# Gate and up projections of an eight-core adaLN block: three groups of 512, 512 and 384 columns in two alternating banks instead of four of 352

## The edit

The gate and up columns of a tile are made in three groups: 512 gate columns, 512 up columns, and the remaining 192 gate and 192 up columns together in one group of 384. Groups go in turn to banks 4 and 5, counted on over the tiles. The first part of `hh` is thus 512 columns wide and the second 192, in ScalarE's and VectorE's work too. All order lists but their very ends are new; among other things the two `hold` entries stand earlier, `stats:0:0` comes ahead of `w_fit:0:0` on GpSimd, and the `w_turn` units of the weights move.

```diff
     "gpsimd": """
-        w_fit:0:0 stats:0:0 w_fit:0:1 w_fill:0:0 w_fit:0:2 w_fill:0:1 set_rows project_qk:0:0 project_qk:0:1 w_fit:0:3
...
+        stats:0:0 w_fit:0:0 w_fit:0:1 w_fill:0:0 w_fill:0:1 w_fit:0:2 set_rows project_qk:0:0 project_qk:0:1 w_fit:0:3
...
     "tensor": """
-        set_c set_qk turn_h:0:0 set_qk_row set_rows project_qk:0:0 project_qk:0:1 project_qk:0:2 set_v project_qk:0:3
-        set_bv states:0:0 w_turn:0:0 fold_v:0:0 w_turn:0:1 turn_r:0:0 attend:0:0 attend:0:1 project_o:0:0 project_o:0:1
-        project_o:0:2 project_o:0:3 turn_h:1:0 w_turn:0:2 hold:0:0 w_turn:0:3 project_qk:1:0 project_qk:1:1
-        project_qk:1:2 project_qk:1:3 hold:0:1 w_turn:0:4 states:1:0 w_turn:0:5 fold_v:1:0 turn_tail:-:0.0 turn_r:1:0
...
+        set_c set_qk turn_h:0:0 hold:0:0 set_qk_row set_rows hold:0:1 project_qk:0:0 project_qk:0:1 project_qk:0:2
+        project_qk:0:3 set_v states:0:0 set_bv fold_v:0:0 w_turn:0:0 w_turn:0:1 turn_r:0:0 attend:0:0 attend:0:1
+        w_turn:0:2 project_o:0:0 project_o:0:1 project_o:0:2 project_o:0:3 w_turn:0:3 turn_h:1:0 w_turn:0:4 w_turn:0:5
+        project_qk:1:0 project_qk:1:1 project_qk:1:2 project_qk:1:3 states:1:0 fold_v:1:0 turn_tail:-:0.0 turn_r:1:0
...
-    HALF = I // 2
+    WIDE = 512
+    REST = I - WIDE
...
-        sg = sb("sg", [P, 2, HALF])
+        sg = sb("sg", [P, I])
...
-        g_bank, u_bank, q_bank, d_bank = bank[4], bank[5], bank[6], bank[7]
+        gu_bank, q_bank, d_bank = [bank[4], bank[5]], bank[6], bank[7]
...
+        def part(h):
+            return slice(WIDE, I) if h else slice(0, WIDE)
+
+        def gu_group(b, t, g):
+
+            return gu_bank[(3 * (b * T + t) + g) % 2]
...
-                reached(act, "gate_mm", b, 2 * T, n)
+                if h == 0:
+                    reached(act, "gate_mm", b, T, t)
+                else:
+                    reached(act, "up_mm", b, 2 * T, n)
                 reached(act, "hh_ready", b, 2 * T, n, 2)
-                act.activation(sg[:, h], g_bank[:, 0:HALF], ACT.Silu).then_inc(S["sg_ready"], 1)
+                gate = gu_group(b, t, 2)[:, 0:REST] if h else gu_group(b, t, 0)[:]
+                act.activation(sg[:, part(h)], gate, ACT.Silu).then_inc(S["sg_ready"], 1)
...
-                dve.tensor_tensor(hh[:, t % 2, h * HALF:(h + 1) * HALF], sg[:, h], u_bank[:, 0:HALF],
-                                  ALU.mult).then_inc(S["hh_ready"], 1)
+                up = gu_group(b, t, 2)[:, REST:2 * REST] if h else gu_group(b, t, 1)[:]
+                dve.tensor_tensor(hh[:, t % 2, part(h)], sg[:, part(h)], up, ALU.mult).then_inc(S["hh_ready"], 1)
...
+            def into(b, t, g):
+
+                out_, cols = gu_group(b, t, g)[:], slice(g * I, g * I + WIDE)
+                w, pick = wgu, lambda k: (slice(None), k, cols)
+                if g == 2:
+                    out_ = out_[:, 0:2 * REST].rearrange("p (g f) -> p g f", g=2)
+                    w = [a[:].rearrange("p k (g f) -> p k g f", g=2) for a in wgu]
+                    pick = lambda k: (slice(None), k, slice(None), slice(WIDE, I))
+                pairs = []
+                for k in range(KC):
+                    pairs += three(tailT, w, (slice(None), t % 2, k), pick(k))
+                return group(out_, pairs)
+
             def gate_up(b, th_):
...
-                for at, bank_, read, made in ((h * HALF, g_bank, "sg_ready", "gate_mm"),
-                                              (I + h * HALF, u_bank, "hh_ready", "up_mm")):
-                    reached(pe, read, b, 2 * T, n, 1)
-                    pairs = []
-                    for k in range(KC):
-                        pairs += three(tailT, wgu, (slice(None), t % 2, k), (slice(None), k, slice(at, at + HALF)))
-                    group(bank_[:, 0:HALF], pairs).then_inc(S[made], 1)
+                if h == 0:
+                    reached(pe, "hh_ready", b, 2 * T, n, 2)
+                    into(b, t, 0).then_inc(S["gate_mm"], 1)
+                    reached(pe, "hh_ready", b, 2 * T, n, 1)
+                    into(b, t, 1).then_inc(S["up_mm"], 1)
+                else:
+                    reached(pe, "sg_ready", b, 2 * T, 2 * t)
+                    into(b, t, 2).then_inc(S["up_mm"], 1)
```

More of the change, by code:

```diff
@@ L37 @@
     "sync": """
-        store_rows spread:0:0 shift:0:3 spread:1:0 spread_gb shift:1:3 spread:2:0 shift:2:3 residual:0:1 spread:3:0
-        residual:0:3 residual:1:1 residual:1:3 residual:2:3 residual:2:1 residual:3:2 residual:3:1 residual:3:3""",
+        store_rows spread:0:0 shift:0:3 spread:1:0 spread_gb shift:1:3 spread:2:0 shift:2:3 spread:3:0 residual:0:3
+        residual:0:1 residual:1:1 residual:1:3 residual:2:3 residual:2:1 residual:3:2 residual:3:1 residual:3:3""",
     "gpsimd": """
-        w_fit:0:0 stats:0:0 w_fit:0:1 w_fill:0:0 w_fit:0:2 w_fill:0:1 set_rows project_qk:0:0 project_qk:0:1 w_fit:0:3
+        stats:0:0 w_fit:0:0 w_fit:0:1 w_fill:0:0 w_fill:0:1 w_fit:0:2 set_rows project_qk:0:0 project_qk:0:1 w_fit:0:3
@@ L42 @@
         project_qk:0:2 project_qk:0:3 shift:0:0 shift:0:1 shift:0:2 shift:0:3 w_fill:0:2 w_fill:0:3 stats:1:0
[L43 to L56, removed]
@@ L57 @@
-        h_fit:3:3.1 h_fill:3:3.0 h_fill:3:3.1 residual:3:1 residual:3:2 residual:3:3""",
-    "scalar": """
[L59 to L83, removed]
@@ new lines @@
+        y_stats:0:0 shift:1:0 shift:1:1 y_stats:0:1 shift:1:2 x1_stats:0:0 shift:1:3 modulate:0:0 project_qk:1:0
+        project_qk:1:1 modulate:0:1 project_qk:1:2 project_qk:1:3 x_fit:0:0 x1_stats:0:1 x_fill:0:0 modulate:0:2
+        x_fit:0:1 modulate:0:3 x_fill:0:1 x_fit:0:2 stats:2:0 x_fill:0:2 h_fit:0:0.- x_fit:0:3 y_stats:1:0 h_fill:0:0.-
+        y_stats:1:1 shift:2:0 shift:2:1 shift:2:2 x_fill:0:3 shift:2:3 x1_stats:1:0 h_fit:0:1.- project_qk:2:0
+        modulate:1:0 project_qk:2:1 modulate:1:1 h_fill:0:1.- residual:0:0 x_fit:1:1 project_qk:2:2 project_qk:2:3
@@ new lines @@
+        x1_stats:1:1 stats:3:0 modulate:1:2 modulate:1:3 x_fill:1:1 h_fit:0:2.- x_fit:1:3 residual:0:1 h_fill:0:2.-
+        h_fit:0:3.- y_stats:2:0 h_fill:0:3.- y_stats:2:1 shift:3:0 x1_stats:2:0 x_fill:1:3 shift:3:1 residual:0:2
+        modulate:2:0 modulate:2:1 h_fit:1:0.- project_qk:3:0 x1_stats:2:1 h_fill:1:0.- project_qk:3:1 modulate:2:2
+        h_fit:1:1.- residual:0:3 x_fit:2:1 modulate:2:3 shift:3:2 h_fill:1:1.- project_qk:3:2 residual:1:0
+        project_qk:3:3 h_fit:1:2.- x_fill:2:1 residual:1:1 h_fill:1:2.- shift:3:3 x_fit:2:3 h_fit:1:3.- h_fill:1:3.-
@@ new lines @@
+        h_fit:2:0.- x_fill:2:3 y_stats:3:0 h_fill:2:0.- y_stats:3:1 x1_stats:3:0 modulate:3:0 modulate:3:1 h_fit:2:1.-
+        residual:1:2 x_fit:3:1 x1_stats:3:1 h_fill:2:1.- modulate:3:2 h_fit:2:2.- residual:1:3 modulate:3:3 h_fill:2:2.-
+        x_fill:3:1 residual:2:0 residual:2:1 h_fit:2:3.- h_fill:2:3.- x_fit:3:3 residual:2:2 h_fit:3:0.- x_fill:3:3
+        h_fill:3:0.- residual:2:3 h_fit:3:1.- h_fill:3:1.- h_fit:3:2.- residual:3:0 h_fill:3:2.- h_fit:3:3.0 h_fit:3:3.1
+        h_fill:3:3.0 h_fill:3:3.1 residual:3:1 residual:3:2 residual:3:3""",
@@ new lines @@
+    "scalar": """
+        set_c stats_join:0:0 w_size:0:0 norm:0:0 norm:0:1 norm:0:2 norm:0:3 set_qk w_size:0:1 turn_h:0:0 set_rows
+        split_rows w_size:0:2 project_qk:0:0 project_qk:0:1 project_qk:0:2 project_qk:0:3 set_v w_size:0:3 spread_r:0:0
+        fold_v:0:0 w_turn:0:0 turn_r:0:0 w_turn:0:1 w_turn:0:2 stats_join:1:0 norm:1:0 y_join:0:0 norm:1:1 norm:1:2
+        norm:1:3 w_turn:0:3 y_join:0:1 turn_h:1:0 w_turn:0:4 x1_join:0:0 modulate:0:0 project_qk:1:0 x1_join:0:1
+        project_qk:1:1 modulate:0:1 keep:0:0 project_qk:1:2 project_qk:1:3 x_size:0:0 modulate:0:2 spread_r:1:0
+        fold_v:1:0 turn_tail:-:0.0 modulate:0:3 w_turn:0:5 turn_r:1:0 x_size:0:1 gate_up:0:0.0 x_size:0:2 stats_join:2:0
+        gate_up:0:0.1 turn_tail:-:0.1 norm:2:0 h_size:0:0.- norm:2:1 norm:2:2 norm:2:3 y_join:1:0 x_size:0:3 turn_h:2:0
+        y_join:1:1 gate_up:0:1.0 gate_up:0:1.1 project_qk:2:0 x1_join:1:0 turn_tail:0.0:0.2 turn_hidden:0:0
+        project_qk:2:1 project_qk:2:2 modulate:1:0 modulate:1:1 h_size:0:1.- project_qk:2:3 gate_up:0:2.0
+        turn_tail:0.1:0.3 turn_hidden:0:1 x_size:1:1 x1_join:1:1 gate_up:0:2.1 keep_late:0:0 stats_join:3:0 fold_v:2:0
+        modulate:1:2 modulate:1:3 gate_up:0:3.0 spread_r:2:0 gate_up:0:3.1 turn_r:2:0 h_size:0:2.- norm:3:0 norm:3:1
+        norm:3:2 keep:1:0 y_join:2:0 x_size:1:3 norm:3:3 h_size:0:3.- turn_tail:0.2:1.0 turn_hidden:0:2 turn_h:3:0
+        gate_up:1:0.0 y_join:2:1 x1_join:2:0 gate_up:1:0.1 turn_tail:0.3:1.1 modulate:2:0 modulate:2:1 project_qk:3:0
+        project_qk:3:1 turn_hidden:0:3 x1_join:2:1 gate_up:1:1.0 h_size:1:0.- modulate:2:2 gate_up:1:1.1 project_qk:3:2
+        modulate:2:3 project_qk:3:3 turn_tail:1.0:1.2 h_size:1:1.- keep_late:1:0 x_size:2:1 gate_up:1:2.0
+        turn_hidden:1:0 gate_up:1:2.1 turn_hidden:1:1 turn_tail:1.1:1.3 h_size:1:2.- fold_v:3:0 gate_up:1:3.0
```

(82 more changed lines are left out.)

47 lines of the change are left out of this document (6 added, 41 removed).

## The computation

```python
mod = (silu(c) @ wmod).reshape(32, 6, 1, 256)      # sa, ca, ga, sb, cb, gb
h = layernorm(x) * (1 + ca) + sa                   # x: 32 x 512 x 256
x = x + ga * attention(h)                          # linear attention, 16 heads, own layer norm
h = layernorm(x) * (1 + cb) + sb

def fp4_linear(x, w):                              # blocks of 16 along the last axis
    return fp4_quant_dequant(x) @ fp4_quant_dequant(w).T

gate, up = fp4_linear(h, w_gate), fp4_linear(h, w_up)   # 256 -> 704 each
x = x + gb * fp4_linear(silu(gate) * up, w_down)        # 704 -> 256
```

## Where the time went without the edit

| | |
|---|---|
| time, median of 3 runs | 254.31 us |
| time of the profiled execution | 254.67 us |
| span of its slowest core (core 4) | 252.9 us |
| spans of all cores | 250.3 to 252.9 us |
| TensorE matmul (PE) busy | 238.4 us, 94% |
| VectorE (DVE) busy | 201.7 us, 80% |
| GpSimd (POOL) busy | 168.8 us, 67% |
| ScalarE (ACT) busy | 125.6 us, 50% |
| PE busy from 80 to 120 us | 40.00 of 40.00 us |
| PE busy from 240 us to the end | 8.69 of 12.90 us |

### Profiler output for the unedited kernel

The page is one execution under the profiler, slowest core; times in us unless marked ns, Lnnn a source line. Parts: engine busy times, 40 slices in busy tenths (PEclk is TensorE's granted clock), DMA queues, the critical chain, the costliest instruction groups (busy, mean ns, idle before and its releaser), DMA issues. The chain is left out here.

```text
span 252.9 us, 4495 instructions; the slowest of 8 cores (250.3 to 252.9 us)
## 1 busy us (share of the span) xinstructions
PE 238.4 (94%) x1410; PEld 208.9 (83%) x1410; DVE 201.7 (80%) x438; ACT 125.6 (50%) x253; POOL 168.8 (67%) x197
## 2 busy tenths in 40 slices
...
PEclk9996799999999999999999999999999999999999
...
DMA packets 4599, 12.98 MB, mean 51 GB/s; under 512 B 728, under 2 KB 1496, under 8 KB 4320
## 3 DMA queue, kind: packets, MB, share of 16 engines
...
## 5 line engine op out<-in xcount | busy, mean ns | idle before, releaser
L1249 PE MATMUL bank<-wgu_hi,tailT_hi 128*128 128x352 f32 x128 | 44.0, 344 | 0.9 <-ACT tailT_hi L842 0.9
L1249 PE MATMUL bank<-wgu_lo,tailT_hi 128*128 128x352 f32 x128 | 41.2, 322 | 0.0
L1249 PE MATMUL bank<-wgu_hi,tailT_lo 128*128 128x352 f32 x128 | 41.2, 322 | 0.0
L657 POOL TENSOR_TENSOR hq<-hq_t,hq_ds 128x704 f32<-128x704 f32 (+1 forms) x17 | 22.8, 1340 | 24.7 <-DVE hq_t L1220 24.6
L1524 PE MATMUL bank<-wdn,hqT 128*128 128x256 f32 x128 | 30.2, 379 | 0.0
L648 POOL TENSOR_TENSOR hq_v<-hh,hq_r 128x704 f32<-128x704 f32 (+1 forms) x17 | 23.0, 1356 | 10.6 <-DVE hq_r L1206 10.6
L1524 PEld LDWEIGHTS bank<-wdn,hqT 128*128 128x128 f32 x128 | 23.9, 190 | 2.9
L1249 PEld LDWEIGHTS bank<-wgu_hi,tailT_hi 128*128 128x128 f32 x128 | 24.0, 188 | 2.1 <-ACT tailT_hi L842 1.1
L850 ACT ACTIVATE sg<-bank 128x352 f32<-128x352 f32 x32 | 14.8, 461 | 20.4 <-PE bank L1249 20.2
L1249 PEld LDWEIGHTS bank<-wgu_lo,tailT_hi 128*128 128x128 f32 x128 | 24.1, 188 | 0.5
L1249 PEld LDWEIGHTS bank<-wgu_hi,tailT_lo 128*128 128x128 f32 x128 | 24.1, 188 | 0.0
...
## 6 DMA issues: line engine op xcount, KB each, us to landing
...
out<-y_out SPq DMA_DIRECT2D x7, 256.0 KB, 2.2
...
```

Of the source, the lines that this page charges most:

```text
L657: pool.tensor_tensor(blocks(hq[:, t % 2, c]), blocks(hq_g[:, c]), spread(hq_ds[:, t % 2, g]), ALU.mult).then_inc(S["hq_ready"], 1)
L1249: last = pe.matmul(out_, a, w, start=n == 0, stop=n == len(pairs) - 1)
```

## Measured

The edit cost 1.7% of the run time.

The changed kernel takes 258.57 us (median of 4 runs, 258.48 to 259.22), the kernel before 254.07 us (4 runs, 253.77 to 254.86). The ratio is 1.017, with a 95% interval of 1.0134 to 1.0206. The forecast was 252.7 us with a range of 250.2 to 255.0 us; time went the other way. In some executions, of the kernel before as well, two or four cores of one die ran at a mean granted clock of 0.82 to 0.96, mostly near 0.89; those executions are left out of every time here and those cores out of every count, and where hardly an execution is left, spans of the other cores are given in place of times.

A forecast was written before the change was run, and what follows sets the result against it. The prediction took TensorE to bound the kernel where the change acts, with VectorE following closely. Its sum was 254.3 - 0.6 (fewer matmuls) - 1.0 (one wait gone) = 252.7 us, with a range of 250.2 to 255.0 us.

The forecast's parts named there:

- The step that failed: Order lists at the head: one TensorE wait of about 1.0 us counted as gone, a possible clock gain not counted.
- That TensorE bounds the kernel: Where the change acts: TensorE busy for 238.4 of 252.9 us, without a gap from 80 to 120 us.
- That 18 matmuls in place of 24 save 0.6 us: Gate and up matmuls: a tile takes 3.80 us in place of 3.84 us, 0.6 us less over 16 tiles.
- One wait of 1.0 us at the head goes: TensorE's waits of 1.02 us for the first batch's normalised rows and 0.93 us behind: one, about 1.0 us, goes.
- The clock at the head might stay high: Granted clock at the head: staying high would save up to some 3 us more; not counted on.
- The rival that it named, 256.0 us: TensorE waits for VectorE some 0.15 us per tile, low-clock dummies add 1 us; slower by over 0.5% had chance 0.17.
- Its second half: Dummy matmuls at the head, run at the low clock, add 1 us on the path.
- the two terms of the sum: Savings subtracted from 254.3 us: 0.6 us for fewer matmuls over the tiles, 1.0 us for one wait at the head.

## Looking back

### Why the prediction was wrong

**The main cause.** The loss comes from the new order of the entries ahead of the first gate and up matmul, and not from the groups, the banks or the later lists. With those entries alone put back in the old order, and the three groups, the two banks and the later lists kept, the kernel took 0.9999 of the time of the kernel before (0.9978 to 1.0019), where the whole change takes 1.017. With the old order the last 172.5 us of a core stay as they are, and the first gate and up matmul comes at a median of 79.8 us in place of 81.9 us.

Two things happen in that head. First, TensorE stands still at 43 to 45 us (0.66 and 1.14 us on the slowest core, for the small operands `t_v` and `bvT` that VectorE makes) and at 64 to 75 us (1.47 and 1.84 us). From 42 to 46 us it is busy for 2.0 to 2.9 of 4.0 us on the eight cores, where the kernel before has 3.3 to 4.0 us. Behind the first place the granted clock falls to its 1.2 GHz level on six of eight cores, behind the second on five. In the same execution the two cores that kept 2.4 GHz had a span of 251.5 us and the slowest one 256.8 us. With three more groups of dummies in those waits, and nothing taken away, the mean span fell from 254.8 to 252.9 us.

Second, the holds moved to the head cost time on the path: moved alone in the kernel before, they kept the clock high on 65 of 78 cores, whose median span was yet 251.8 us against 249.5 us for full-clock cores of the kernel before. The time is 0.9996 of before then. With the holds of the changed kernel moved back behind the weight transposes, the mean span was 254.5 us in place of 254.8 us, so they are not what makes the change slow. The change pays for the clock at the head and loses the clock later all the same.

**The step that failed.** The prediction took the new order of the head as one wait of 1.0 us won, with a clock that could only rise, and put nothing in its sum for waits that the moved entries lay bare. The slowest core instead came to its first gate and up matmul 4.6 us later (84.24 against 79.61 us), with the low clock in two places where the kernel before, on seven of its eight cores, had it in neither. From there on both kernels take the same, so all of the slowdown lies in this step.

**That TensorE bounds the kernel: right.** It is busy for 242.3 of 256.8 us, and the slowest core is late by what TensorE lost.

**That 18 matmuls in place of 24 save 0.6 us: wrong.** The step took 0.23 us for 512 columns and 0.174 us for 384, from two starts with two decimals, and was a difference of two near numbers. In the trace of the changed kernel twelve matmuls of 512 columns take 2.81 us (84.24 to 87.05 us), 0.234 us each, and six of 384 take 1.05 us (88.43 to 89.48 us). That is 3.86 us per tile against 3.84 us for the 24 matmuls of the kernel before, which start 0.16 us apart. From the first gate and up matmul to the end both kernels take the same, medians of 172.6 and 172.7 us. The Trainium skill, page "TensorE: Matmul & The Clock Gate", section "Back-to-back issue gap", gives the distance of two isolated matmuls as columns / 2.4 + 2.5 ns; it has thus a constant of 2.5 ns per matmul, and an estimate by it is 18 against 24 constants per tile, 0.24 us over 16 tiles. The trace agrees that the number of matmuls hardly matters, though its distances are longer, 234 ns where the formula has 216 ns.

**One wait of 1.0 us at the head goes: wrong.** The wait for the normalised rows did go, but the next one grew from 0.93 to 1.78 us, and the matmul behind it starts at 22.41 us instead of 22.31 us. The profile names nothing that ends this second wait, so what sets 22.3 us is open.

**The clock at the head might stay high: right, and worth nothing.** The low clock between 19 and 32 us is gone on seven of eight cores. In the kernel before the core that lost it in two slices came to its first product with the normalised activations at 32.8 us, and one that lost it in part of one slice at 31.2 us. A core of the changed kernel at the high clock throughout also came there at 31.2 us, with a hold of 1.38 us right ahead; the medians of eight cores are 31.4 and 31.3 us.

**The rival that it named, 256.0 us: wrong place, and too small.** It put 0.15 us per tile on TensorE waiting for VectorE to read the two banks (16 tiles and the 1 us below add up to 256.1 us). No such wait is there: behind 85 us in the trace the slowest core waits for 1.6 us in all, none of it for `hh` or `sg`, and all eight cores take 172.5 to 172.7 us from the first gate and up matmul on. Its second half, dummies run at the low clock that cost 1 us on the path, was right in kind; they ran at the high clock and cost about 2 us by the comparison above. What the prediction lacked was the question of what the moved entries uncover. In the kernel before, a part of the first projection stood at 40 to 42 us, weight transposes at 45 to 49 us, and holds and transposes at 61 to 64 and 70 to 72 us on the slowest core, between entries that wait for VectorE. The diff shows that they left, and the clock that had fallen behind the waits at 21 us was a warning.

**The range** went wrong with that: it allowed for 255.0 us at most. In the changed kernel the cores with a mean clock of 0.993 had spans of 252.1 to 253.6 us and those at 0.973 of 255.8 to 257.4 us, more than 2 us between them, while the two terms of the sum are 1.6 us together.

**What stays open.** Why the clock falls at 46 us is only partly shown. With dummies in the 1.1 us wait ahead of the fold (the product of `bvT` and `s_f`) it still fell there on three of four cores, while the second fall, at 73 us, was gone on all four. With a weight transpose in that wait it fell there on all eight. The old order of the head cures the first fall on all eight cores, and the second on seven, as many as in the kernel before. Which of its entries cures the first was not separated; no run put back `project_qk:0:3` alone, which in the old order fills the time ahead of `t_v`.
